# Attention on one core: the product with the values is taken at every second block of keys, and the loops are written out

## The chip, the cores and the metric

The kernel runs on one core of one Trainium2 chip. The metric is the device time of one execution in microseconds (us), smaller is better. TensorE, VectorE, ScalarE, GpSimd and SyncE are written PE, DVE, ACT, POOL and SP, as the profile writes them.

## The reference

The input is one feature map of 512 channels and 64 x 64 = 4096 positions. A group norm, three 1x1 projections, an attention of 8 heads of 64 channels whose similarity is a negative squared distance, an output projection with a residual, and then a second group norm with a convolution along the channels and a second residual:

```python
q, k, v = (to_tokens(_conv1x1(fmap, w, gain_in)) for w in (wq, wk, wv))   # (8, 4096, 64)
AA = jnp.sum(q * q, axis=-1)
qk = jnp.einsum('bid,bjd->bij', q, k)
sim = -(AA[:, :, None] + AA[:, None, :] - 2.0 * qk) * scale
attn = jax.nn.softmax(sim, axis=-1)
out = jnp.einsum('bij,bjd->bid', attn, v)
```

## The kernel before

The kernel has three stages: `projections`, `attention`, `output_and_convolution`. Only `attention` is touched. It works on tiles of one pair of heads by 512 queries: 4 pairs by 8 chunks of queries are 32 tiles. Within a tile the 4096 keys are 32 blocks of 128 (`jt`), taken in 8 steps of 4 blocks.

For a block of keys, `score` (L623) issues four terms, each a matmul for each of the two heads. A head has 64 channels, so one head's matmul uses rows 0 to 63 of the PE array and the other's rows 64 to 127, and they run as a pair. ACT turns the scores of a block into 128x1024 exponentials in one instruction (`exponentials`, L727), into one of 16 slots of `probs`. The scores have two places in PSUM, so the scores of block `jt` wait for the exponentials of block `jt - 2`.

`times_v` (L639) multiplies the exponentials of a block by the values: two matmuls of fp32, one for each head, that use all 128 rows and one half of the columns each; the profile shows them as four matmul instructions with `128*64` in their form, where the scores have `64*128`. A step issues the four `times_v` of the four blocks of the step before, after all its scores. They wait only for exponentials that are 4 to 7 blocks old.

The softmax needs the row maximum ahead of the exponentials. For the next tile (for chunk 0, the tile after that), `maximum_pair` (L604) issues one coarse score matmul per head and block of keys, into a ring of 3 PSUM banks (`ring`, `RING = 3`); DVE adds a column and takes the running maximum with one instruction for each (L767, L766 for the first block). A pair takes two banks. `bank_free` (L593) makes each of the two wait until the reader of the use three back is done (`max_read`), so the second pair of a burst waits for the reader of the first bank of the first pair. There is one pair for each block of keys, so 8 DVE instructions for each step.

At the end of step 6 DVE turns the running maximum and reduces it (`row_maxima`, L789 and L794). In step 7, ahead of the tenth term, PE turns it once more (`turn_maxima`, L620) into a bank of the ring, DVE copies it (`copy_maxima`, L803), and SP sends it by two small DMAs to the row of `q_ext` that the fourth score term of the next tile reads.

The sum over the exponentials (the denominator) is taken by POOL: of every 16 blocks, POOL adds ten (L886), and six are added by DMAs that POOL issues (L895, L900), each of which waits for the one before. In step 1 of the next tile DVE adds the two partial sums (`sum_denominators`, L811), at the end of step 2 PE sums over the partitions (`denominators`, L645, in the form of `times_v`), ACT copies (`copy_denominators`, after block 11), DVE inverts it in two pieces of 256 columns at the ends of steps 3 and 4 (`invert`, L820), and POOL normalises. ACT copies the product with the values out of PSUM (`copy_out`, L734) in the next tile, after block 4; PE waits for it (`out_copied`) ahead of the tile's first `times_v`.

On PE and DVE, tiles 0 to 2 and the last three are written out, and the 26 tiles between them are 13 turns of a loop over two tiles (`Fori`, L703, L857). ACT writes out two tiles and loops over the other 30. POOL and SP are written out throughout.

Of the kernel before, what the change touches and what calls it, by code (L numbers as in the profile page):

```python
# [38 lines left out]
P = 128  # L39
CT = C // P  # L40
CH = 512
# [17 lines left out]
MAXIMA_BEFORE = (4, 8, 12)  # L59
# [356 lines left out]
def attention(nc, ident_d, q_s, k_s, v_s, aa_s, aa_full_s, o_s):  # L416

    with ExitStack() as ctx:
# [79 lines left out]
        def _(sp):  # L498
# [35 lines left out]
            sp.wait_ge(k_ext_set, 3)  # L534
# [3 lines left out]
            def load_r(tile):  # L538

                slot = tile % 2  # L540
                sp.wait_ge(r_copied, tile + 1)
                for h in range(2):
                    sp.dma_start(q_ext[h * D:h * D + 1, slot, :].rearrange("o (b n) -> o b n", n=32).bitcast(F32),
                                 r_row[QB // 2 * h:QB // 2 * (h + 1), slot, :].bitcast(F32)
                                 ).then_inc(r_loaded[slot], 16)

            def store(tile):
                sp.wait_ge(normalised, tile + 1)
                sp.dma_start(o_s[tile, :, :], out_norm[:, tile % 2, :]).then_inc(out_stored[tile % 2], 16)

            sp.wait_ge(q_ext_set, 3)
            load_r(0)
            for tile in range(TILES):
                pair, t = divmod(tile, NCH)
                slot = tile % 2
                sp.wait_ge(scores_ready, JT * tile + 1)
# [6 lines left out]
                if t == NCH - 2 and pair + 1 < HEADS // 2:  # L563

                    for c in range(NCH):
                        sp.wait_ge(max_read, taken_through(tile + 1, c, 3, 1))
                        load_k_max(pair + 1, c)
                if t == NCH - 1 and pair + 1 < HEADS // 2:
                    for c in range(NCH):
                        if c == NCH - 2:  # L570
                            load_r(tile + 1)
                        sp.wait_ge(scores_ready, JT * tile + 4 * (c + 1))
                        sp.wait_ge(probs_used, JT * tile + 4 * (c + 1))
# [5 lines left out]
            for s in range(2):  # L579
                sp.wait_ge(out_stored[s], 16 * TILES // 2)  # L580

        @block.tensor
        def _(pe):
            pe.wait_ge(consts_loaded, 16)
            pe.wait_ge(ones_set, 1)
# [7 lines left out]
            def bank_free(tile, use, start):  # L593

                before = use - RING
                if before == DEN_USE:
                    if not start:
                        pe.wait_ge(den_copied, tile)
                elif before == TURN_USE:
                    pe.wait_ge(r_copied, tile + 2)  # L600
# [3 lines left out]
            def maximum_pair(tile, slot, c, s, start):  # L604

                if s == 0:
                    ahead = tile + 1 if c else tile + 2
                    if c == 0:
                        pe.wait_ge(qm_loaded[slot], 16 * QM_DMAS * (ahead // 2 + 1))
                    pe.wait_ge(km_loaded[c], 16 * KM_DMAS * (ahead // NCH + 1))  # L610
# [5 lines left out]
            def turn_maxima(tile, chunk_ahead=True):  # L616
                pe.wait_ge(r_ready, tile + 1)
# [5 lines left out]
            def score(tile, slot, jt, term, start):  # L623
                if term == 0 and not (start and jt < 2):
                    pe.wait_ge(probs_ready, JT * tile + jt - 1)
                if term == 3 and jt == 0:
                    pe.wait_ge(r_loaded[slot], 32 * (tile // 2 + 1))
# [10 lines left out]
            def times_v(tile, jt):  # L638
                pe.wait_ge(probs_ready, JT * tile + jt + 1)  # L639
# [5 lines left out]
            def denominators(tile, last_tile=False):  # L645
                pe.wait_ge(den_summed, tile + 1)
# [7 lines left out]
            def attend(tile, slot, start=False, ahead=2):  # L654


                pe.wait_ge(qab_loaded[slot], 16 * QAB_DMAS * (tile // 2 + 1))
                for step in range(STEPS):
                    pe.wait_ge(kab_loaded[step], 16 * KAB_DMAS * (tile // NCH + 1))
# [23 lines left out]
            pe.wait_ge(qm_loaded[0], 16 * QM_DMAS)  # L683
            for c in range(NCH):
                pe.wait_ge(km_loaded[c], 16 * KM_DMAS)
                for s in range(4):
                    i = 4 * c + s
                    if i >= 2:
                        pe.wait_ge(first_read, 2 * (i - 1))
                    for h in range(2):  # L690
                        maximum(0, c, s, h, scores[:, i % 2, h, :]).then_inc(first_ready, 1)
            pe.wait_ge(qm_loaded[1], 16 * QM_DMAS)
# [18 lines left out]
            pe.wait_ge(den_copied, TILES - 1)  # L711
# [3 lines left out]
        def _(act):  # L715
            def exponentials(tile, jt, start):
                act.wait_ge(scores_ready, JT * tile + jt + 1)
                if not (start and jt < PSLOTS):

                    act.wait_ge(probs_used, JT * tile + jt - PSLOTS + 1)  # L720
                    before = tile if jt >= PSLOTS else tile - 1
                    j = (jt - PSLOTS) % JT
                    if j in POOL_JTS:
                        act.wait_ge(pool_added, POOL_OPS * before + pool_ops_through(j))
                    else:
                        act.wait_ge(dma_added, 16 * (len(DMA_JTS) * before + DMA_JTS.index(j) + 1))
# [3 lines left out]
            def copy_out(tile, first=False):  # L730
                act.wait_ge(probs_used, JT * (tile + 1))
                if not first:
                    act.wait_ge(normalised, tile)
                nc.scalar.copy(out_raw[:, :], out_ps[:, :]).then_inc(out_copied, 1)  # L734

            def copy_denominators(tile):
                act.wait_ge(den_ready, tile + 1)
                wait(act, den_inverted, 2 * tile)
# [9 lines left out]

            attend(0, start=True)
            attend(1)  # L750
            with act.Fori(0, TILES - 2, 1) as k:
                attend(k + 2)
# [4 lines left out]
        def _(dve):  # L757
# [12 lines left out]
            def maxima(ahead, c, blocks=range(4)):  # L770

                for s in blocks:
                    for h in range(2):
                        taken = taken_through(ahead, c, s, h)
                        dve.wait_ge(max_ready, taken)
                        if c == 0 and s == 0:
                            dve.wait_ge(max_turned, ahead)
                        else:
                            dve.wait_ge(max_read, taken - 2)
                        maximum(c, s, h, ring[:, use_of(c, s, h) % RING, :]).then_inc(max_read, 1)  # L780

            def row_maxima(tile, first=False):

                if first:
                    dve.wait_ge(first_read, UNITS)
                else:
                    dve.wait_ge(max_read, UNITS * tile)
                    dve.wait_ge(r_ready, tile)
                nc.vector.transpose(run_turned[:, :, :].rearrange("p h n -> p (h n)"),  # L789
                                    run_max[:, :, :].rearrange("p h n -> p (h n)")).then_inc(max_turned, 1)  # L790
                dve.wait_ge(max_turned, tile + 1)
                if not first:
                    dve.wait_ge(r_turned, tile)
# [4 lines left out]
            def copy_maxima(tile, half):  # L798

                slot = half[1]  # L800
                dve.wait_ge(r_turned, tile + 1)
                dve.wait_ge(r_loaded[slot], 32 * half[0])
# [4 lines left out]
            def sum_denominators(tile, slot):  # L807
                dve.wait_ge(dma_added, 16 * len(DMA_JTS) * (tile + 1))
                dve.wait_ge(pool_added, POOL_OPS * (tile + 1))
                dve.wait_ge(den_ready, tile)  # L810
                nc.vector.tensor_tensor(den_sum[:, :, :], den_dma[:, slot, :, :], den_pool[:, slot, :, :],  # L811
                                        ALU.add).then_inc(den_summed, 1)
                dve.wait_ge(den_summed, tile + 1)

            def invert(tile, part):
                if part == 0:
                    dve.wait_ge(den_copied, tile + 1)
                    dve.wait_ge(normalised, tile)
# [470 lines left out]
```

## Time and profile before

| | |
|---|---|
| Time, median of 3 runs | 2940.29 us (2940.21 to 2947.28) |
| The profiled execution's own time | 2938.41 us |
| Span of the profiled execution | 2936.6 us |
| PE busy | 2796.1 us (95%) |
| DVE busy | 1872.1 us (64%) |
| POOL busy | 1907.6 us (65%) |
| ACT busy | 1248.1 us (43%) |
| Granted TensorE clock, mean | 0.982 |

The span is the time from the first to the last instruction, and the profiled execution's own time lies 1.8 us above it. Matmuls overlap, and a matmul counts as busy from its start to a modelled end, so 95% does not say that PE works at its peak. The starts of instructions are measured; gaps between starts are what can be added up. The attention stage lies between about 380 and 2772 us.

### The profile page before, as it was taken

The numbers are of one execution on the slowest core, as the hardware profiler recorded it, in microseconds if no ns is written. First come the engines' busy times: TensorE is split into PE (matmuls) and PEld (weight loads), VectorE is DVE, ScalarE is ACT, GpSimd is POOL, SyncE is SP. The second block draws the span as 40 slices with busy tenths as digits, with TensorE's granted clock in tenths as the row PEclk, the third lists the DMA queues.
The fourth block names the chain that finished last, engine by engine and source line by source line (L and its number), as shares of the span: only waits on it lengthen the run. The fifth ranks groups of instructions, "written<-read, shape, count | busy, mean of one in ns | idle before, by whom it ended". The sixth has DMA issues, their size and how long they took to land. (4 is left out here: it accounts for less than half of the span.)

```text
span 2936.6 us, 50822 instructions
## 1 busy us (share of the span) xinstructions
PE 2796.1 (95%) x16420; PEld 1553.3 (53%) x16420; DVE 1872.1 (64%) x2601; ACT 1248.1 (43%) x1378; POOL 1907.6 (65%) x1085
## 2 busy tenths in 40 slices
PE   4999689999999999999999999999999999999797
PEld 3888445555455555454555454545554545555385
DVE  6332576666676666666666666666666666674267
ACT  2444134444444444444444444444444444444313
POOL 1111257777777777777777777777777777777503
PEclk9999789999999999999999999999999999999898
DMA  5444634444466644444556444445664444444543
GB/s 215 152 155 154 194 81 93 101 101 101 98 125 146 146 100 102 96 101 102 123 137 156 98 101 100 101 96 116 138 167 101 101 97 101 104 95 91 142 168 115
DMA packets 178978, 353.06 MB, mean 120 GB/s; under 512 B 47651, under 2 KB 64609, under 8 KB 177697
## 3 DMA queue, kind: packets, MB, share of 16 engines
q0 software_dynamic: 55296, 201.35, 34.2%
q1 hardware_dynamic: 123424, 148.31, 15.7%
q8 instruction: 158, 2.59, 0.4%
q14 instruction: 100, 0.81, 0.1%
HBM read 89.03 MB, written 59.11 MB: 50 GB/s over the span
## 5 line engine op out<-in xcount | busy, mean ns | idle before, releaser
L767 DVE SCALAR_TENSOR_TENSOR p_run_max<-p_ring,p_aa_col,p_run_max 128x512 f32<-128x512 f32 x1922 | 1316.9, 747 | 683.6 <-PE p_ring L590 674.6
L727 ACT ACTIVATE p_probs<-p_scores 128x1024 f32<-128x1024 f32 x1024 | 1050.2, 1027 | 1229.5 <-PE p_scores L633 1170.1
L886 POOL TENSOR_TENSOR p_den_pool<-p_den_pool,p_probs 128x1024 f32<-128x1024 f32 x576 | 1446.6, 2511 | 167.8 <-ACT p_probs L727 135.5
L641 PE MATMUL p_out<-p_probs,p_v 128*64 128x512 f32 x4096 | 935.5, 599 | 0.0
L633 PE MATMUL p_scores<-p_q_hl,p_k_hl 64*128 64x512 f32 x6144 | 921.3, 401 | 9.8 <-issue 6.7
L633 PEld LDWEIGHTS p_scores<-p_q_hl,p_k_hl 64*128 64x128 f32 x6144 | 560.4, 185 | 303.5 <-issue 219.7
L641 PEld LDWEIGHTS p_out<-p_probs,p_v 128*64 128x64 f32 x4096 | 271.3, 136 | 503.7 <-issue 498.0
L590 PE MATMUL p_ring<-p_q_max,p_k_max 64*128 64x512 f32 x1984 | 472.6, 469 | 29.1 <-DVE p_run_max L767 13.2
L895 POOL DMA_DIRECT2D p_den_dma<-p_probs x352 | 308.9, 878 | 257.6 <-DMA p_den_dma<-p_probs 203.5
L633 PE MATMUL p_scores<-p_q_ext,p_k_ext 64*128 64x512 f32 x2048 | 408.0, 390 | 0.0
L590 PEld LDWEIGHTS p_ring<-p_q_max,p_k_max 64*128 64x128 f32 x1984 | 192.3, 184 | 303.7 <-DVE p_run_max L767 253.9
L633 PEld LDWEIGHTS p_scores<-p_q_ext,p_k_ext 64*128 64x128 f32 x2048 | 197.7, 185 | 41.3
L357 POOL TENSOR_TENSOR p_sq_lo<-p_v_and_sq,p_sq_hi 128x512 fp32r<-128x512 f32 x32 | 41.3, 1290 | 231.3 <-ACT p_sq_hi L269 231.3
L328 DVE SCALAR_TENSOR_TENSOR p_qk_st<-p_acc,p_qk_st 128x512 fp32r<-128x512 f32 x64 | 44.2, 691 | 156.0 <-ACT p_sq_hi L269 125.2
L820 DVE RECIPROCAL p_den_inv<-p_den_raw 128x256 f32<-128x256 f32 x64 | 111.3, 1742 | 25.0 <-ACT p_den_raw L739 25.0
L886 POOL TENSOR_TENSOR p_den_pool<-p_probs 128x1024 f32<-128x1024 f32 x32 | 75.8, 2367 | 68.2 <-ACT p_probs L727 68.1
L390 PE MATMUL p_acc<-p_xn_hi,p_w_hi 128*128 128x512 f32 x256 | 100.8, 394 | 10.0 <-DVE p_xn_lo L316 8.9
L390 PE MATMUL p_acc<-p_xn_hi,p_w_lo 128*128 128x512 f32 x256 | 100.5, 393 | 0.0
L390 PE MATMUL p_acc<-p_xn_lo,p_w_hi 128*128 128x512 f32 x256 | 100.5, 393 | 0.0
L900 POOL DMA_DIRECT2D p_den_dma<-p_probs x32 | 19.2, 599 | 113.4 <-ACT p_probs L727 103.8
L811 DVE TENSOR_TENSOR p_den_sum<-p_den_dma,p_den_pool 128x1024 f32<-128x1024 f32 x32 | 53.0, 1657 | 51.4 <-DMA p_den_dma<-p_probs 51.4
L1166 POOL TENSOR_SCALAR p_o_raw<-p_y,p_mean 128x512 f32<-128x512 f32 x8 | 15.1, 1890 | 102.4 <-DVE p_minus_mean L1121 102.4
(115 smaller groups left out, 1538.6 us busy)
## 6 DMA issues: line engine op xcount, KB each, us to landing
p_den_dma<-p_probs POOLq DMA_DIRECT2D x384, 512.0 KB, 4.5
q_scratch<-p_qk_st SPq DMA_DIRECT2D x32, 512.0 KB, 2.8
k_scratch<-p_qk_st SPq DMA_DIRECT2D x32, 512.0 KB, 2.8
p_q_hl<-q_scratch SPq DMA_DIRECT2D x32, 512.0 KB, 4.9
p_k_hl<-k_scratch SPq DMA_DIRECT2D x32, 512.0 KB
p_x<-x_in SPq DMA_DIRECT2D x8, 1024.0 KB, 12.2
v_scratch<-p_v_and_sq SPq DMA_DIRECT2D x32, 256.0 KB, 2.3
p_q_max<-q_scratch SPq DMA_DIRECT2D x32, 256.0 KB, 3.6
```

The lines of the kernel that those rows point to most:

```text
L328: nc.vector.scalar_tensor_tensor(out=qk_st[:, kind, 1, :], in0=acc[:, (3 * m + kind) % 4, :], scalar=GAIN, in1=qk_st[:, kind, 0, :].bitcas ...
L357: nc.gpsimd.tensor_tensor(sq_lo[:, m % 2, :], sq[:, m % 2, :], sq_hi[:, m % 2, :].bitcast(F32), ALU.subtract).then_inc(sq_lo_done, 1)
L390: last = nc.tensor.matmul(acc[:, p % 4, :], stationary, moving, start=(i == 0), stop=(i == 3 * CT - 1))
L590: return nc.tensor.matmul(out, k_max[rows, jt * P:(jt + 1) * P], q_max[rows, slot, :], start=True, stop=True)
L633: last = nc.tensor.matmul(scores[:, jt % 2, h, :], weight, moving, start=(term == 0), stop=(term == 3))
L641: last = nc.tensor.matmul(out_ps[h * D:(h + 1) * D, :], v_sb[:, jt, h * D:(h + 1) * D], probs[:, jt % PSLOTS, h, :], start=(jt == 0), stop ...
L727: nc.scalar.activation(probs[:, jt % PSLOTS, :, :], scores[:, jt % 2, :, :], ACT.Exp, scale=0.25).then_inc(probs_ready, 1)
L767: return nc.vector.scalar_tensor_tensor(out=run_max[:, h, :], in0=scored, scalar=own, in1=run_max[:, h, :], op0=ALU.add, op1=ALU.max)
L811: nc.vector.tensor_tensor(den_sum[:, :, :], den_dma[:, slot, :, :], den_pool[:, slot, :, :], ALU.add).then_inc(den_summed, 1)
L820: nc.vector.reciprocal(den_inv[:, cols], den_raw[:, cols]).then_inc(den_inverted, 1)
L886: nc.gpsimd.tensor_tensor(den_pool[:, slot, :, :], before, probs[:, jt % PSLOTS, :, :], ALU.add).then_inc(pool_added, 1)
L895: nc.gpsimd.dma_start(den_dma[:, slot, :, :], probs[:, jt % PSLOTS, :, :], accum_op=ALU.add).then_inc(dma_added, 16)
```

## The change

The order of the instructions in a tile changes on PE and DVE, and all loops of the stage are written out.

- On PE, `times_v` comes two blocks at a time, after the second and after the fourth block of each step, instead of four after the fourth. The places of `maximum_pair` (one behind each block's scores), of `turn_maxima` and of `denominators` (end of step 2) stay.
- On DVE, the maxima of a step come as two halves of two blocks. `invert` is four pieces of 128 columns, one behind each half of steps 3 and 4. `sum_denominators` stays behind the last maxima of step 1, `row_maxima` behind the last of step 6. In step 7 `copy_maxima` stands ahead of the second half, as before.
- On ACT, `copy_out` follows block 3 instead of block 4. On POOL, `normalise` waits for four pieces.
- `Fori` is gone on PE, ACT and DVE: all 32 tiles are written out. Waits go through `wait`, which leaves out a wait for a count of zero or less; otherwise they are the same.

```diff
-MAXIMA_BEFORE = (4, 8, 12)
@@ PE, attend
-                    for i in range(4 * STEP):
-                        if step == STEPS - 1 and i == TURN_BEFORE and ahead:
-                            turn_maxima(tile + 1, chunk_ahead=(ahead == 2))
-                        if maxima and i in MAXIMA_BEFORE:
-                            maximum_pair(tile, 1 - slot if chunk else slot, chunk, MAXIMA_BEFORE.index(i), start)
-                        score(tile, slot, STEP * step + i // 4, i % 4, start)
-                    if maxima:
-                        maximum_pair(tile, 1 - slot if chunk else slot, chunk, 3, start)
-
-                    if step == 0 and not start:
-                        for jt in range(JT - STEP, JT):
-                            times_v(tile - 1, jt)
-                    if step == 1 and not start:
-                        pe.wait_ge(out_copied, tile)
-                    if step >= 1:
-                        for jt in range(STEP * (step - 1), STEP * step):
-                            times_v(tile, jt)
+                    for jt in range(STEP):
+                        for term in range(4):
+                            if step == STEPS - 1 and 4 * jt + term == TURN_BEFORE and ahead:
+                                turn_maxima(tile + 1, chunk_ahead=(ahead == 2))
+                            score(tile, slot, STEP * step + jt, term, start)
+                        if maxima:
+                            maximum_pair(tile, 1 - slot if chunk else slot, chunk, jt, start)
+                        if jt % 2 == 0:
+                            continue
+
+                        if step == 0 and not start:
+                            for back in (jt - 1, jt):
+                                times_v(tile - 1, JT - STEP + back)
+                        if step == 1 and jt == 1 and not start:
+                            wait(pe, out_copied, tile)
+                        if step >= 1:
+                            for back in (jt - 1, jt):
+                                times_v(tile, STEP * (step - 1) + back)
@@ PE (and in the same way ACT and DVE)
-            attend(0, 0, start=True)
-            attend(1, 1)
-            attend(2, 0)
-            with pe.Fori(0, (TILES - 6) // 2, 1) as k:
-                attend(2 * k + 3, 1)
-                attend(2 * k + 4, 0)
-            attend(TILES - 3, 1)
-            attend(TILES - 2, 0, ahead=1)
-            attend(TILES - 1, 1, ahead=0)
+            for tile in range(TILES):
+                attend(tile, tile % 2, start=(tile == 0), ahead=min(2, TILES - 1 - tile))
@@ ACT
-                    if jt == STEP and not start:
+                    if jt == STEP - 1 and not start:
                         copy_out(tile - 1)
@@ DVE, attend
-                    if chunk and ahead:
-                        maxima(tile + 1, chunk)
-                    if step == STEPS - 2 and ahead:
-                        row_maxima(tile + 1)
-                    if step == STEPS - 1 and ahead:
-                        if ahead == 2:
-                            maxima(tile + 2, 0, range(0, 2))
-                        copy_maxima(tile + 1, after)
-                        if ahead == 2:
-                            maxima(tile + 2, 0, range(2, 4))
-
-                    if step == 1 and not start:
-                        sum_denominators(tile - 1, 1 - slot)
-                    if step in (3, 4) and not start:
-                        invert(tile - 1, step - 3)
+                    for half in range(2):
+                        if step == STEPS - 1 and half == 1 and ahead:
+                            copy_maxima(tile + 1, after)
+                        if ahead >= (1 if chunk else 2):
+                            maxima(tile + 1 if chunk else tile + 2, chunk, (2 * half, 2 * half + 1))
+                        if step == STEPS - 2 and half == 1 and ahead:
+                            row_maxima(tile + 1)
+                        if step == 1 and half == 1 and not start:
+                            sum_denominators(tile - 1, 1 - slot)
+                        if step in (3, 4) and not start:
+                            invert(tile - 1, 2 * (step - 3) + half)
@@ DVE, invert
-                cols = slice(part * CH // 2, (part + 1) * CH // 2)
+                cols = slice(part * P, (part + 1) * P)
```

## Rows read from the trace of the kernel before

**Rows 1.** The page: span and busy time of PE.
```profile
span 2936.6 us, 50822 instructions
PE 2796.1 (95%) x16420; PEld 1553.3 (53%) x16420; DVE 1872.1 (64%) x2601; ACT 1248.1 (43%) x1378; POOL 1907.6 (65%) x1085
```

**Rows 2.** The page's costliest groups: busy us, mean ns, idle before.
```profile
L886 POOL TENSOR_TENSOR p_den_pool<-p_den_pool,p_probs 128x1024 f32<-128x1024 f32 x576 | 1446.6, 2511 | 167.8 <-ACT p_probs L727 135.5
...
L895 POOL DMA_DIRECT2D p_den_dma<-p_probs x352 | 308.9, 878 | 257.6 <-DMA p_den_dma<-p_probs 203.5
...
L820 DVE RECIPROCAL p_den_inv<-p_den_raw 128x256 f32<-128x256 f32 x64 | 111.3, 1742 | 25.0 <-ACT p_den_raw L739 25.0
```

**Rows 3.** Timeline of DVE: one denominator sum per tile; start us, us.
```profile
469.57 1.36 DVE L811 TENSOR_TENSOR p_den_sum<-p_den_dma,p_den_pool 128x1024 f32<-128x1024 f32 x1
...
544.58 1.50 DVE L811 TENSOR_TENSOR p_den_sum<-p_den_dma,p_den_pool 128x1024 f32<-128x1024 f32 x1
...
2631.07 1.53 DVE L811 TENSOR_TENSOR p_den_sum<-p_den_dma,p_den_pool 128x1024 f32<-128x1024 f32 x1
```

**Rows 4.** Timeline of PE, a step inside the loop.
```profile
1507.95 0.96 PE L633 MATMUL p_scores<-p_q_hl,p_k_hl 64*128 64x512 f32 x6
...
1510.22 0.51 PE L590 MATMUL p_ring<-p_q_max,p_k_max 64*128 64x512 f32 x2
...
1511.57 0.50 PE L590 MATMUL p_ring<-p_q_max,p_k_max 64*128 64x512 f32 x2
...
1516.93 0.97 PE L633 MATMUL p_scores<-p_q_hl,p_k_hl 64*128 64x512 f32 x6
```

**Rows 5.** Timeline of PE, step 0 of tile 29, which is written out.
```profile
2539.91 0.96 PE L633 MATMUL p_scores<-p_q_hl,p_k_hl 64*128 64x512 f32 x6
...
2540.95 0.39 PE L590 MATMUL p_ring<-p_q_max,p_k_max 64*128 64x512 f32 x2
2541.18 0.84 PE L633 MATMUL p_scores<-p_q_hl,p_k_hl 64*128 64x512 f32 x6
...
2542.27 0.50 PE L590 MATMUL p_ring<-p_q_max,p_k_max 64*128 64x512 f32 x2
...
2543.68 0.50 PE L590 MATMUL p_ring<-p_q_max,p_k_max 64*128 64x512 f32 x2
...
2545.08 0.49 PE L590 MATMUL p_ring<-p_q_max,p_k_max 64*128 64x512 f32 x2
2545.51 3.65 PE L641 MATMUL p_out<-p_probs,p_v 128*64 128x512 f32 x16
2549.09 0.50 PE L633 MATMUL p_scores<-p_q_hl,p_k_hl 64*128 64x512 f32 x2
```

**Rows 6.** Timeline of PE's weight loads in the same step's values.
```profile
2545.50 0.20 PEld L641 LDWEIGHTS p_out<-p_probs,p_v 128*64 128x64 f32 x4 [0.24 <-issue]
2545.99 0.14 PEld L641 LDWEIGHTS p_out<-p_probs,p_v 128*64 128x64 f32 x2 [0.28 <-issue]
2546.42 0.14 PEld L641 LDWEIGHTS p_out<-p_probs,p_v 128*64 128x64 f32 x2 [0.29 <-issue]
```

**Rows 7.** Timeline of DVE: row maxima of the tile before, maxima of the same step.
```profile
2528.26 1.25 DVE L789 STREAM_TRANSPOSE p_run_turned<-p_run_max 128x1024 f32<-128x1024 f32 x1
2529.54 1.22 DVE L794 TENSOR_REDUCE p_part_max<-p_run_turned 128x32 f32<-128x1024 f32 x1
...
2541.38 5.61 DVE L767 SCALAR_TENSOR_TENSOR p_run_max<-p_ring,p_aa_col,p_run_max 128x512 f32<-128x512 f32 x8 [3.53 <-PE p_ring L590]
```

**Rows 8.** Timeline of PE around the turn in step 7.
```profile
2532.89 0.40 PE L633 MATMUL p_scores<-p_q_hl,p_k_hl 64*128 64x512 f32 x2
...
2533.56 0.74 PE L633 MATMUL p_scores<-p_q_hl,p_k_hl 64*128 64x512 f32 x4
```

**Rows 9.** Timeline of PE behind a turn of the loop.
```profile
1500.00 0.50 PE L590 MATMUL p_ring<-p_q_max,p_k_max 64*128 64x512 f32 x2 [2.28 <-issue]
```

**Rows 10.** The instructions of `p_r_row`: the DMAs to the next tile's `q_ext`.
```profile
DMA to landing us min/median/max: 1.6/1.7/3.4
```

More of the change, by code:

```diff
@@ L533, in _ @@
             load_q(0, 0, 0)
-            sp.wait_ge(k_ext_set, 3)
+            wait(sp, k_ext_set, 3)
             for c in range(NCH):
@@ L540, in load_r @@
                 slot = tile % 2
-                sp.wait_ge(r_copied, tile + 1)
+                wait(sp, r_copied, tile + 1)
                 for h in range(2):
@@ L547, in store @@
             def store(tile):
-                sp.wait_ge(normalised, tile + 1)
+                wait(sp, normalised, tile + 1)
                 sp.dma_start(o_s[tile, :, :], out_norm[:, tile % 2, :]).then_inc(out_stored[tile % 2], 16)
-            sp.wait_ge(q_ext_set, 3)
+            wait(sp, q_ext_set, 3)
             load_r(0)
@@ L555, in _ @@
                 slot = tile % 2
-                sp.wait_ge(scores_ready, JT * tile + 1)
+                wait(sp, scores_ready, JT * tile + 1)
                 if tile + 2 < TILES:
@@ L565, in _ @@
                     for c in range(NCH):
-                        sp.wait_ge(max_read, taken_through(tile + 1, c, 3, 1))
+                        wait(sp, max_read, taken_through(tile + 1, c, 3, 1))
                         load_k_max(pair + 1, c)
@@ L571, in _ @@
                             load_r(tile + 1)
-                        sp.wait_ge(scores_ready, JT * tile + 4 * (c + 1))
-                        sp.wait_ge(probs_used, JT * tile + 4 * (c + 1))
+                        wait(sp, scores_ready, JT * tile + 4 * (c + 1))
+                        wait(sp, probs_used, JT * tile + 4 * (c + 1))
                         load_k_and_v(pair + 1, c)
@@ L597, in bank_free @@
                     if not start:
-                        pe.wait_ge(den_copied, tile)
+                        wait(pe, den_copied, tile)
                 elif before == TURN_USE:
-                    pe.wait_ge(r_copied, tile + 2)
+                    wait(pe, r_copied, tile + 2)
                 else:
@@ L608, in maximum_pair @@
                     if c == 0:
-                        pe.wait_ge(qm_loaded[slot], 16 * QM_DMAS * (ahead // 2 + 1))
-                    pe.wait_ge(km_loaded[c], 16 * KM_DMAS * (ahead // NCH + 1))
+                        wait(pe, qm_loaded[slot], 16 * QM_DMAS * (ahead // 2 + 1))
+                    wait(pe, km_loaded[c], 16 * KM_DMAS * (ahead // NCH + 1))
                 for h in range(2):
@@ L616, in turn_maxima @@
             def turn_maxima(tile, chunk_ahead=True):
-                pe.wait_ge(r_ready, tile + 1)
+                wait(pe, r_ready, tile + 1)
                 if chunk_ahead:
@@ L638, in times_v @@
             def times_v(tile, jt):
-                pe.wait_ge(probs_ready, JT * tile + jt + 1)
+                wait(pe, probs_ready, JT * tile + jt + 1)
                 for h in range(2):
@@ L645, in denominators @@
             def denominators(tile, last_tile=False):
-                pe.wait_ge(den_summed, tile + 1)
+                wait(pe, den_summed, tile + 1)
                 if not last_tile:
@@ L747, in attend @@
                         copy_denominators(tile - 1)
[L749 to L752, printed above, removed]
+            for tile in range(TILES):
+                attend(tile, start=(tile == 0))
             copy_out(TILES - 1)
@@ L774, in maxima @@
                         taken = taken_through(ahead, c, s, h)
-                        dve.wait_ge(max_ready, taken)
+                        wait(dve, max_ready, taken)
                         if c == 0 and s == 0:
-                            dve.wait_ge(max_turned, ahead)
+                            wait(dve, max_turned, ahead)
                         else:
-                            dve.wait_ge(max_read, taken - 2)
+                            wait(dve, max_read, taken - 2)
                         maximum(c, s, h, ring[:, use_of(c, s, h) % RING, :]).then_inc(max_read, 1)
@@ L800, in copy_maxima @@
                 slot = half[1]
-                dve.wait_ge(r_turned, tile + 1)
-                dve.wait_ge(r_loaded[slot], 32 * half[0])
+                wait(dve, r_turned, tile + 1)
+                wait(dve, r_loaded[slot], 32 * half[0])
                 nc.vector.tensor_reduce(r_row[:, slot, :],
@@ L853, in _ @@
             maxima(1, 0, range(2, 4))
-            attend(0, 0, start=True)
-            attend(0, 1)
-            attend(1, 0)
-            with dve.Fori(0, (TILES - 6) // 2, 1) as k:
-                attend(k + 1, 1)
-                attend(k + 2, 0)
-            attend(TILES // 2 - 2, 1)
-            attend(TILES // 2 - 1, 0, ahead=1)
-            attend(TILES // 2 - 1, 1, ahead=0)
+            for tile in range(TILES):
+                attend(tile // 2, tile % 2, start=(tile == 0), ahead=min(2, TILES - 1 - tile))
             sum_denominators(TILES - 1, 1)
-            for part in range(2):
+            for part in range(4):
                 invert(TILES - 1, part)
@@ L880, in add @@
                 slot = tile % 2
-                pool.wait_ge(probs_ready, JT * tile + jt + 1)
+                wait(pool, probs_ready, JT * tile + jt + 1)
                 wait(pool, pool_added, POOL_OPS * tile + k - 1)
@@ L903, in normalise @@
                 slot = tile % 2
-                pool.wait_ge(den_inverted, 2 * (tile + 1))
-                pool.wait_ge(out_copied, tile + 1)
+                wait(pool, den_inverted, 4 * (tile + 1))
+                wait(pool, out_copied, tile + 1)
                 wait(pool, out_stored[slot], 16 * (tile // 2))
```

74 lines of the change are left out of this document (37 added, 37 removed).

## The prediction

> **What bounds the kernel now.** I read the page first. PE is busy 95% of the span [rows 1], but a matmul counts until its modelled end, so this only says that PE's order of starts sets the time. What the reader is to see in the timeline is where a start comes later than the matmul ahead of it asks for.
>
> Second, the length of a tile. DVE sums the denominators once in each tile, so the starts of that instruction are a clock. From the one that runs in tile 1 to the one in tile 30 there are 30 of them, over 29 tiles: 2631.07 - 469.57 = 2161.5 us, 74.53 us each [rows 3].
>
> Third, PE's own timeline of one step. A step inside the loop takes 1516.93 - 1507.95 = 8.98 us [rows 4], a step in a tile that is written out 2549.09 - 2539.91 = 9.18 us [rows 5]. Both have the same work; they differ in the distance from one pair of maxima to the next, 1.35 us in the loop [rows 4] and 1.41 and 1.40 us written out [rows 5].
>
> The written-out step, gap by gap [rows 5]: first scores to first maxima 1.04, first to second maxima 1.32, second to third 1.41, third to fourth 1.40, fourth maxima to the values 0.43, the 16 instructions of the values 3.58. Sum 9.18.
>
> Now which of these gaps is PE's own. A pair takes 0.23 us, as from 2540.95 to 2541.18 [rows 5]. Four score pairs and one pair of maxima would be 1.15 us at most. So 1.41 is a wait, and DVE is its source: its 8 instructions take 5.61 us without a pause, 1.40 for two [rows 7]. The ring is what couples them. DVE starts on the first maxima at 2541.38, 0.43 after they start; the second pair needs the bank that this instruction reads, and comes 2542.27 - 2541.38 = 0.89 later. So even the second pair of a burst is late: unheld it would come 4 x 0.23 + 0.23 = 1.15 after the first, not 1.32. In the 3.58 us of the values DVE has nothing from the ring and idles: 3.53 us ahead of its burst [rows 7]. That is what the change goes after.
>
> ACT and POOL do not set the time. ACT is busy for 43% of the span, DVE for 64% [rows 1]. POOL has per tile 18 + 1 adds of about 2.51 us, 12 issues of about 0.88 and a normalisation; with the 203.5 us over 32 tiles that it waits for its DMAs [rows 2] that is about 47.7 + 10.5 + 1.3 + 6.4 = 66 us (the normalisation taken at half an add, as its operands have half the columns). It would bound a tile below 66 us, and not one of 73.
>
> **The change, part by part.**
>
> *The new half-step on PE.* It is: scores, maxima, scores, maxima, four pairs of value instructions. The first gaps are those with which every step begins already: 1.04 and 1.32 [rows 5]. The second cannot shorten, since the second pair still needs the bank that DVE reads 0.43 after the first pair starts, and `RING` stays 3. Then 0.43 to the values. Their pairs start at 2545.50, 2545.99 and 2546.42 [rows 6]: 0.49 for the first, 0.43 for each other. With eight pairs and 3.58 in all, the last takes 3.58 - 0.49 - 6 x 0.43 = 0.51 until the next scores. Four pairs take 0.49 + 2 x 0.43 + 0.51 = 1.86. So a half-step is 1.04 + 1.32 + 0.43 + 1.86 = 4.65 and a step 9.30 us; with the third digit kept, 9.31.
>
> Against the written-out step this removes two gaps of 1.41 and 1.40 that DVE paced, and adds a second 1.04, 1.32 and 0.43 and 0.14 of values: +2.93 - 2.81 = +0.12 to 0.13. Nearly all of the stall is given back to the change between the two forms of matmul. Its price for one round, from the rows: 0.43 instead of 0.23 into the values, 0.49 instead of 0.43 behind their first pair, 0.51 instead of 0.43 out of them, and about 0.11 behind the first scores, whose 1.04 is four pairs (0.92) and 0.12: together 0.46 us. Eight more rounds per tile are 3.7 us.
>
> The Trainium skill bears on this (TensorEngine Tiling (Array Packing), section Key Properties): changing the tiling mode, not just the tile, drains TensorE. By that rule a second change per step costs; whoever overlooks it gets 9.31 - 0.46 = 8.85 us for a step, and a faster kernel. The trace agrees with the rule, at about 0.46 us for one round.
>
> *DVE's pieces.* In a half-step DVE starts at 1.04 + 0.43 = 1.47 and is done with four maxima 2 x 1.40 later at 4.27; its next begins at 4.65 + 1.47 = 6.12. So 1.85 us are free. A quarter of the inversion is 0.87 by half of 1.742 [rows 2]; bounds are that and the full 1.74 (if the cost did not shrink at all), and both fit; I take 0.9. The sum of the denominators takes 1.36 to 1.53 [rows 3] and fits too, with 0.3 us to spare; uncovered it would cost its overhang, in one step per tile. I take nothing for both.
>
> *Row maxima at the end of step 6* do not fit: 2529.54 + 1.22 - 2528.26 = 2.50 us [rows 7]. They start at about 4.3 and end at 6.8, 0.7 behind 6.12, and the second pair of the next half-step waits for what comes after. +0.7 us per tile. Before, the values hid them (3.58 us).
>
> *The turn* costs its own switch wherever it stands: 2533.56 - 2532.89 = 0.67 instead of 0.23 [rows 8], +0.44. Before, the turn and what it moved cost 75.0 - 8 x 9.18 - 0.86 = 0.7 us in a written-out tile, where 75.0 is 544.58 - 469.57 [rows 3] and 0.86 are the two pairs in the form of the values that `denominators` adds.
>
> *Out to the next tile.* `copy_maxima` feeds SP's two DMAs, 1.7 us to landing [rows 10]. Behind the turn PE still has 0.34, three score pairs and a pair of maxima (0.9), another half burst (1.3 at most), 0.43 and 1.86 of values, and the three terms ahead of the one that needs the row (0.8): 5.6 us against about 0.5 for DVE, 1.2 for two issues and 1.7: covered by 2 us. `copy_out` behind block 3 waits for the last values, and stands in ACT's queue ahead of block 4, whose scores come 1 us later: no cost. Nothing new stands ahead of SP's or POOL's waits, and they have time.
>
> *A tile then:* 8 x 9.31 + 0.86 + 0.7 + 0.44 = 76.5 us.
>
> *The loops.* Behind each turn of the loop PE stands still, 2.28 us in one case [rows 9]. Two tiles in the loop are 16 x 8.98 + 2 x (0.86 + 0.66) = 146.7; the mean of 74.53 makes them about 149, so a turn costs on average 2.2 us. That goes, 13 times: -28 us. Being written out costs +0.2 on each of some 208 steps: +42 us. Alone, writing out would so bring 29 x (75.0 - 74.53) = +13 us. I see no stall for instructions in the tiles that are already written out: 75.0 is accounted for by its steps.
>
> The Trainium skill says (Runtime: NRT & Kernel Launch, section Instruction fetch mechanics) that a taken branch makes the sequencer wait for a fetch, and that kernels prefer to be unrolled. The trace agrees on the stall; by the rule alone the removal of the loops would bring -28 us, by the rows of the written-out steps +13.
>
> **The sum.** 29 tiles at 76.5 are 2219 us against 2161.5: +57.9 with the digits kept. Tile 0 (no values in its step 0) adds 1.4 and tile 30 1.5; tile 31 has no maxima and does not change. 2938.4 + 60.8 = 2999 for the profiled execution, whose own time lies 1.9 us under the median. I predict 3000 us, 2% slower. No change would be within 0.3%, about what a measurement of this kernel can tell.
>
> **The rivals.**
>
> - *The switch is cheaper than I read it* (other side). For it: its four parts are differences of 0.06 to 0.2 us, and part may be latency that four value pairs hide otherwise. Against: the same gaps stand in every step. If it cost nothing, a tile is 76.5 - 3.7 = 72.8 us, and the time 2938 - 50 - 2 = about 2886. It decides from 9.31 - (76.5 - 74.53) / 8 = 9.06 us per step, when a round costs 0.21 instead of 0.46. The same side is reached if the ring does not hold the second pair (1.15 for 1.32): a step is 8.97, a tile 73.8, the time about 2917. Against that: DVE's start and the bank order are as now. Together 9%.
> - *Written-out steps keep the loop's pace.* The second pair comes 1.23 behind the first, since the loop's pair stands at 1510.22, 2.27 behind the scores [rows 4], and 1.04 of it is the first gap. A step is 9.13, a tile 75.1, the time about 2956. Against: tiles 1 and 29 show otherwise. 8%.
> - *DVE's pieces overhang.* If each of the five (four inversions and the sum) delayed the next maxima by 0.3 us, a tile is 1.5 us longer: 3045. For it: only 0.3 us to spare for the sum. 9%.
> - *Fetching the instructions stalls PE* now that 32 tiles are written out, say one stall as large as the one of rows 9 in each tile: 3000 + 32 x 2.2 = about 3070. Against: tiles 1, 2 and 29 show none. 4%.
> - *The interleave does nothing*, as DVE was no bound: then only writing out counts, 2938 + 13 = 2951, 0.4% slower. Against: the 1.40 of both engines. 2%.
>
> **How the numbers follow.** My forecast has 68%, with a range of its own of 2985 to 3015 (0.5 us per tile either way for the row maxima, the turn and the sum). The range of 8 in 10 takes in the loop's pace and half of the overhang: 2950 to 3025. Faster 9%, same 3% (the edge of the first two rivals), slower 88%.
>
> **What would show it.** In the profile of the changed kernel: PE's starts in an ordinary half-step at 0, 1.04, 2.36, 2.79 and 4.65; the values in groups of 8 instructions; the sums of the denominators 76.5 us apart with no difference between odd and even tiles; DVE idle in two pieces of about 1.85 us; the half-step behind the row maxima 0.7 longer. A first gap below 1.04, or values that leave in less than 1.86, would make it wrong towards faster; an idle PE with "issue" in the middle of a tile towards slower.

## The result: 3% slower, 1% more than forecast

| | before | changed |
|---|---|---|
| Time, median | 2940.25 us (2939.56 to 2947.28) | 3027.24 us (3025.01 to 3028.45) |
| Span of the profiled execution | 2936.6 us | 3026.7 us |
| Granted TensorE clock, mean | 0.982 | 0.983 |

The ratio is 1.0295 (1.0281 to 1.0309). The direction was forecast, with a time of 3000 us; the measured time lies 27 us above that and 2 us above the range. Where do the 27 us come from?

First PE's timeline of the changed kernel, in the place of [rows 5]: two half-steps of step 1 of a tile and the first of step 2 (start us, us).

```profile
696.50 0.96 PE L632 MATMUL p_scores<-p_q_hl,p_k_hl 64*128 64x512 f32 x6
...
697.53 0.39 PE L589 MATMUL p_ring<-p_q_max,p_k_max 64*128 64x512 f32 x2
...
698.86 0.50 PE L589 MATMUL p_ring<-p_q_max,p_k_max 64*128 64x512 f32 x2
699.29 1.94 PE L640 MATMUL p_out<-p_probs,p_v 128*64 128x512 f32 x8
701.16 0.96 PE L632 MATMUL p_scores<-p_q_hl,p_k_hl 64*128 64x512 f32 x6
...
705.82 0.97 PE L632 MATMUL p_scores<-p_q_hl,p_k_hl 64*128 64x512 f32 x6
...
706.85 0.40 PE L589 MATMUL p_ring<-p_q_max,p_k_max 64*128 64x512 f32 x2
...
709.06 0.51 PE L589 MATMUL p_ring<-p_q_max,p_k_max 64*128 64x512 f32 x2 [0.90 <-DVE p_run_max L758]
709.49 1.94 PE L640 MATMUL p_out<-p_probs,p_v 128*64 128x512 f32 x8
711.36 0.50 PE L632 MATMUL p_scores<-p_q_hl,p_k_hl 64*128 64x512 f32 x2
```

The ordinary half-steps are those of the forecast: starts at 0, 1.03, 2.36, 2.79 and 4.66. The third is not: its second pair comes 2.21 behind the first, and it takes 711.36 - 705.82 = 5.54 us. It is the half-step behind the sum of the denominators, which DVE takes at the end of step 1. DVE and POOL at that moment:

```profile
702.62 2.81 DVE L758 SCALAR_TENSOR_TENSOR p_run_max<-p_ring,p_aa_col,p_run_max 128x512 f32<-128x512 f32 x4 [1.84 <-PE p_ring L589]
705.35 2.77 DVE L802 TENSOR_TENSOR p_den_sum<-p_den_dma,p_den_pool 128x1024 f32<-128x1024 f32 x1
708.16 2.81 DVE L758 SCALAR_TENSOR_TENSOR p_run_max<-p_ring,p_aa_col,p_run_max 128x512 f32<-128x512 f32 x4
```
```profile
704.66 2.37 POOL L865 TENSOR_TENSOR p_den_pool<-p_den_pool,p_probs 128x1024 f32<-128x1024 f32 x1
```

The sum takes 2.77 us and not the 1.36 to 1.53 of [rows 3]. It ends 1.09 us after POOL's add (704.66 + 2.37 = 707.03; 705.35 + 2.77 = 708.12), and the next maxima start at 708.16 instead of at 706.85 + 0.43 = 707.28. 0.88 us are lost. The sum is as long in nearly every tile:

```profile
L802 DVE TENSOR_TENSOR p_den_sum<-p_den_dma,p_den_pool x32: 1224/2762/3715, 473.2 to 2850.3; 128x1024 f32<-128x1024 f32 x32
```

(minimum, median and maximum in ns, first and last start). From the first of these sums to the thirtieth, whose rows follow, 29 tiles take 2721.25 - 473.24 = 2248.0 us, 77.52 each. The row maxima (L780, L785) overhang too, as forecast: the second of them ends at 677.66 + 1.22 = 678.88, and the maxima that wait for it start beside its end, at 678.79.

```profile
473.24 2.75 DVE L802 TENSOR_TENSOR p_den_sum<-p_den_dma,p_den_pool 128x1024 f32<-128x1024 f32 x1
...
2721.25 2.77 DVE L802 TENSOR_TENSOR p_den_sum<-p_den_dma,p_den_pool 128x1024 f32<-128x1024 f32 x1
```
```profile
677.66 1.22 DVE L785 TENSOR_REDUCE p_part_max<-p_run_turned 128x32 f32<-128x1024 f32 x1
678.79 1.40 DVE L757 TENSOR_SCALAR p_run_max<-p_ring,p_aa_col 128x512 f32<-128x512 f32 x2
```

On PE this is step 7, whose second half holds the turn:

```profile
676.73 0.97 PE L632 MATMUL p_scores<-p_q_hl,p_k_hl 64*128 64x512 f32 x6
...
679.68 0.50 PE L589 MATMUL p_ring<-p_q_max,p_k_max 64*128 64x512 f32 x2 [0.59 <-DVE p_run_max L757]
...
681.98 0.50 PE L632 MATMUL p_scores<-p_q_hl,p_k_hl 64*128 64x512 f32 x2
...
687.18 0.96 PE L632 MATMUL p_scores<-p_q_hl,p_k_hl 64*128 64x512 f32 x6
```

The half-steps take 5.25 and 5.20 us, 0.59 and 0.54 more than an ordinary one of 4.66.

The trace of the kernel before has the same law. All its sums, then the sum in one tile and POOL's adds beside it:

```profile
L811 DVE TENSOR_TENSOR p_den_sum<-p_den_dma,p_den_pool x32: 1224/1690/2141, 469.6 to 2761.7; 128x1024 f32<-128x1024 f32 x32
```
```profile
841.32 2.14 DVE L811 TENSOR_TENSOR p_den_sum<-p_den_dma,p_den_pool 128x1024 f32<-128x1024 f32 x1
```
```profile
837.18 5.19 POOL L886 TENSOR_TENSOR p_den_pool<-p_den_pool,p_probs 128x1024 f32<-128x1024 f32 x2
```

841.32 + 2.14 = 843.46, and 837.18 + 5.19 = 842.37: again 1.09 behind POOL. So the sum has no fixed duration. It takes 1.22 us where POOL adds nothing (the last two tiles), and otherwise it ends 1.08 to 1.10 us behind the add that POOL has under way, in all 30 other tiles of both kernels. Before, it began with 0.28 to 1.06 us of that add left, and it was hidden behind 3.58 us of values. In the changed kernel 1.67 to 1.70 us are left (2.4 to 2.6 in three tiles), and only 1.86 us of values stand over it.

The Trainium skill states this mechanism (SBUF — State Buffer, section Who interferes with whom): a VectorE instruction with two SBUF inputs contends with a GpSimd instruction that reads SBUF, and the one that is later is held until the other ends. The trace agrees, with 1.09 us after the end of the add in both kernels, 0.13 less than the 1.22 us that the sum takes alone.

### The profile page after: what moved, and what is told of

It is laid out like the page before. It is cut to its first block and busy times, and to the rows that moved or that the text cites. A ratio compares the mean times of both kernels' runs of the same rounds, so it can differ in the third digit from the quotient of the medians.

```text
span 3026.7 us, 45536 instructions
## 1 busy us (share of the span) xinstructions
PE 2861.0 (95%) x16420; PEld 1547.5 (51%) x16420; DVE 1947.3 (64%) x2665; ACT 1253.9 (41%) x1378; POOL 1899.3 (63%) x1085
## 5 line engine op out<-in xcount | busy, mean ns | idle before, releaser
L758 DVE SCALAR_TENSOR_TENSOR p_run_max<-p_ring,p_aa_col,p_run_max 128x512 f32<-128x512 f32 x1922 | 1352.1, 746 | 692.6 <-PE p_ring L589 691.5
L865 POOL TENSOR_TENSOR p_den_pool<-p_den_pool,p_probs 128x1024 f32<-128x1024 f32 x576 | 1406.4, 2442 | 265.0 <-ACT p_probs L720 237.0
L640 PE MATMUL p_out<-p_probs,p_v 128*64 128x512 f32 x4096 | 992.5, 605 | 0.0
L632 PE MATMUL p_scores<-p_q_hl,p_k_hl 64*128 64x512 f32 x6144 | 938.6, 408 | 0.0
L632 PEld LDWEIGHTS p_scores<-p_q_hl,p_k_hl 64*128 64x128 f32 x6144 | 541.3, 185 | 504.2 <-issue 412.6
L589 PE MATMUL p_ring<-p_q_max,p_k_max 64*128 64x512 f32 x1984 | 445.5, 438 | 62.7 <-DVE p_run_max L758 31.2
L640 PEld LDWEIGHTS p_out<-p_probs,p_v 128*64 128x64 f32 x4096 | 248.6, 136 | 420.6 <-issue 408.3
L589 PEld LDWEIGHTS p_ring<-p_q_max,p_k_max 64*128 64x128 f32 x1984 | 200.7, 184 | 282.4 <-DVE p_run_max L758 198.5
L811 DVE RECIPROCAL p_den_inv<-p_den_raw 128x128 f32<-128x128 f32 x128 | 119.8, 940 | 21.6 <-ACT p_den_raw L732 21.6
L802 DVE TENSOR_TENSOR p_den_sum<-p_den_dma,p_den_pool 128x1024 f32<-128x1024 f32 x32 | 87.8, 2745 | 51.8 <-DMA p_den_dma<-p_probs 51.8
L879 POOL DMA_DIRECT2D p_den_dma<-p_probs x32 | 19.2, 599 | 111.8 <-ACT p_probs L720 73.1
```

Source lines behind the costliest of these rows:

```text
L589: return nc.tensor.matmul(out, k_max[rows, jt * P:(jt + 1) * P], q_max[rows, slot, :], start=True, stop=True)
L632: last = nc.tensor.matmul(scores[:, jt % 2, h, :], weight, moving, start=(term == 0), stop=(term == 3))
L640: last = nc.tensor.matmul(out_ps[h * D:(h + 1) * D, :], v_sb[:, jt, h * D:(h + 1) * D], probs[:, jt % PSLOTS, h, :], start=(jt == 0), stop ...
L758: return nc.vector.scalar_tensor_tensor(out=run_max[:, h, :], in0=scored, scalar=own, in1=run_max[:, h, :], op0=ALU.add, op1=ALU.max)
L865: nc.gpsimd.tensor_tensor(den_pool[:, slot, :, :], before, probs[:, jt % PSLOTS, :, :], ALU.add).then_inc(pool_added, 1)
```

## The experiments

All times are medians of 3 rounds beside runs of the kernel before (2939.5 for the first four, 2940.6 for the next four, 2941.6 for the last).

### Only the loops written out

The order of the kernel before; `Fori` replaced as in the change.

```diff
-            with pe.Fori(0, (TILES - 6) // 2, 1) as k:
-                attend(2 * k + 3, 1)
-                attend(2 * k + 4, 0)
+            for tile in range(TILES):
+                attend(tile, tile % 2, start=(tile == 0), ahead=min(2, TILES - 1 - tile))
```

> Only the loops are written out; the order of the kernel before is kept. By the rows of the written-out tiles each ordinary step takes 9.18 us (8.98 in the loop), the stalls behind the turns of the loop are gone, and a tile takes 75.0 us instead of 74.53: about +13 us against the kernel before, 2953, ratio 1.004 to 1.005. Rival: the stalls behind the loop's turns are the larger term and the slow pace belongs to the edges of the stage: then about -28 us, ratio 0.990.

Measured: 2953.15 us, ratio 1.0045 (1.003 to 1.0059), as expected. The slow pace of written-out steps costs more than the stalls of the loop.

### The changed kernel with its loops put back

`Fori` stands on PE, ACT and DVE as in the kernel before; the order within a tile is that of the change.

> The changed kernel with the loops of the kernel before put back. If the pace of a written-out burst is what the loops avoid, the second maxima stand 1.23 us behind the first instead of 1.32, a half-step takes 4.56 to 4.57 us instead of 4.66, a tile 1.4 us less, and each of 13 turns gives back 2.2 us of stall: 3027 - 39 + 28 = about 3016, ratio 1.026 to the kernel before. Rival: the interleave is slow only because it is written out; then the time falls under 2950.

Measured: 3036.24 us, ratio 1.0327 (1.031 to 1.0345), 20 us above the expectation. Its PE, an ordinary half-step and the one behind the sum:

```profile
700.19 0.96 PE L632 MATMUL p_scores<-p_q_hl,p_k_hl 64*128 64x512 f32 x6
...
701.22 0.39 PE L589 MATMUL p_ring<-p_q_max,p_k_max 64*128 64x512 f32 x2
...
702.46 0.50 PE L589 MATMUL p_ring<-p_q_max,p_k_max 64*128 64x512 f32 x2
702.89 1.94 PE L640 MATMUL p_out<-p_probs,p_v 128*64 128x512 f32 x8
704.75 0.97 PE L632 MATMUL p_scores<-p_q_hl,p_k_hl 64*128 64x512 f32 x6
...
708.35 0.49 PE L589 MATMUL p_ring<-p_q_max,p_k_max 64*128 64x512 f32 x2 [1.26 <-DVE p_run_max L767]
708.78 1.94 PE L640 MATMUL p_out<-p_probs,p_v 128*64 128x512 f32 x8
710.64 0.96 PE L632 MATMUL p_scores<-p_q_hl,p_k_hl 64*128 64x512 f32 x6
```

The pace is as expected: 1.24 from pair to pair and 4.56 for the half-step. The half-step behind the sum takes 5.89 us, where 5.54 less the gain in pace would be 5.45, since at this pace the sum meets POOL's add at another point:

```profile
L811 DVE TENSOR_TENSOR p_den_sum<-p_den_dma,p_den_pool x32: 1226/3026/3437, 473.1 to 2855.2; 128x1024 f32<-128x1024 f32 x32
```

That is 0.44 us in each of 26 looped tiles, 11 to 12 of the 20 us. By the starts of the sums, a looped tile with a turn takes 2.45 us more than one without (78.98 against 76.53), where 2.2 were expected: 3 us more. About 5 us stay open. The interleave is slow with or without loops.

### The sum half a step earlier

```diff
-                        if step == 1 and half == 1 and not start:
+                        if step == 1 and half == 0 and not start:
                             sum_denominators(tile - 1, 1 - slot)
```

> The changed kernel with the sum of the denominators on VectorE one half-step earlier (after the first half of step 1), nothing else. Theory A: this instruction reads two SBUF operands and stands until the add that GpSimd has under way ends, and then takes 1.1 us; in the changed kernel 1.67 us of an add are left when it begins (2.76 in all), one half-step earlier it begins 1.8 us into an add with 0.6 us left, so it takes 1.7 us, fits the 1.85 us that are free, and the half-step of 5.53 us falls to 4.66: a tile of 76.5 us, about 3000 us, ratio 1.020. Theory B: the instruction is slow for what it reads (the sums just landed by DMA) or for the values that PE multiplies beside it: then it takes 2.7 us there as well and the time stays at 3027.

Measured: 2999.57 us, ratio 1.020 (1.0183 to 1.0218), as theory A has it. DVE, PE and POOL of this kernel:

```profile
700.10 1.62 DVE L802 TENSOR_TENSOR p_den_sum<-p_den_dma,p_den_pool 128x1024 f32<-128x1024 f32 x1
702.10 2.81 DVE L758 SCALAR_TENSOR_TENSOR p_run_max<-p_ring,p_aa_col,p_run_max 128x512 f32<-128x512 f32 x4 [0.38 <-DVE p_den_sum L802]
```
```profile
705.30 0.96 PE L632 MATMUL p_scores<-p_q_hl,p_k_hl 64*128 64x512 f32 x6
...
709.96 0.97 PE L632 MATMUL p_scores<-p_q_hl,p_k_hl 64*128 64x512 f32 x6
```
```profile
698.26 5.71 POOL L865 TENSOR_TENSOR p_den_pool<-p_den_pool,p_probs 128x1024 f32<-128x1024 f32 x2 [1.46 <-ACT p_probs L720]
```

The same instruction on the same data takes 1.62 instead of 2.77 us, because it meets POOL elsewhere, and the half-step that took 5.54 takes 4.66 (709.96 - 705.30). The sum goes ahead of POOL's second add: the two adds take 5.71 us together, where two take 4.91 elsewhere in the changed kernel. So the delay goes the other way too. Theory B is out.

### The sum on GpSimd

```diff
-                        if step == 1 and half == 1 and not start:
-                            sum_denominators(tile - 1, 1 - slot)
@@ POOL, behind the DMA of block 0
+                    if jt == SUM_AFTER and tile:
+                        sum_denominators(tile - 1)
```

> The changed kernel with the sum of the denominators on GpSimd, behind its first DMA of the next tile, instead of on VectorE. GpSimd has about 66 us of work in a tile of 77, and gets 2.4 more. Theory A (VectorE's sum waits for GpSimd's add and overhangs the free time by 0.87 us in each tile): the half-step of 5.53 us becomes 4.66, a tile 76.5 us, about 3000 us, ratio 1.020. Theory B (the 0.87 us are the cost of denominators on PE, in step 2, and not of the sum): still 77.4 us per tile and 3027.

Measured: 2998.75 us, ratio 1.020 (1.0183 to 1.0217). With the sum gone from DVE the 28 us are gone, and what is left is the forecast. `denominators` stands on PE as before, so theory B is out here as well.

### One wait instead of two

Written out, the order of the kernel before. Where one of the two banks last held the denominators or the turned maxima, both waits stay.

```diff
-                for h in range(2):
-                    bank_free(tile, use_of(c, s, h), start)
+                banks = [use_of(c, s, h) for h in range(2)]
+                if all(use - RING not in (DEN_USE, TURN_USE) for use in banks):
+                    banks = banks[1:]
+                for use in banks:
+                    bank_free(tile, use, start)
```

> The order of the kernel before, written out (2953), and ahead of a pair of maxima PE waits only for the reader of the later of the two banks, where it waited for both one after the other (the count of the later implies the earlier). Theory: the slow pace of written-out bursts (1.40 us from pair to pair, against 1.35 in the loop) is the second wait, 0.08 us behind the first, on a chain that decides; with it gone a step takes 8.97 us, a tile 73.3, about 2902 us, ratio 0.987 to the kernel before. Rival: the pace is another property of written-out code; then nothing changes: 2953, ratio 1.0045.

Measured: 2904.65 us, ratio 0.9878 (0.9862 to 0.9895): faster than both kernels, and 48.5 us less than the same code with two waits. PE:

```profile
638.24 0.39 PE L590 MATMUL p_ring<-p_q_max,p_k_max 64*128 64x512 f32 x2
...
639.47 0.50 PE L590 MATMUL p_ring<-p_q_max,p_k_max 64*128 64x512 f32 x2
...
640.81 0.50 PE L590 MATMUL p_ring<-p_q_max,p_k_max 64*128 64x512 f32 x2
...
642.15 0.49 PE L590 MATMUL p_ring<-p_q_max,p_k_max 64*128 64x512 f32 x2
642.58 3.65 PE L644 MATMUL p_out<-p_probs,p_v 128*64 128x512 f32 x16
646.16 0.97 PE L636 MATMUL p_scores<-p_q_hl,p_k_hl 64*128 64x512 f32 x6
```

From pair to pair it takes 1.34 us (1.23 to the second pair), the pace of the loop [rows 4], where [rows 5] have 1.40 (and 1.32). The pace of written-out steps is thus the pace of the second wait. No run takes the wait out of the looped kernel, which has both waits and keeps the fast pace.

### One wait, values at every eighth block

```diff
-                    if step >= 1:
-                        for jt in range(STEP * (step - 1), STEP * step):
+                    if step in (2, 4, 6):
+                        for jt in range(STEP * (step - 2), STEP * step):
                             times_v(tile, jt)
```

The last eight of a tile follow after step 0 of the next; the sum stands behind step 0, both inversions behind step 4.

> The same, and the values are taken at every eighth block instead of every fourth (after steps 0, 2, 4, 6). Theory: a round of changes between the two forms of matmul costs 0.46 us; four rounds fewer per tile save 1.8, while the pairs at the start of a burst that are not fully held by VectorE (1.04 and 1.23 instead of 1.35) are had half as often: in all 17.8 us for two steps instead of 17.94, a tile 72.7 us, about 2884 us, ratio 0.981. Rival: VectorE's pace decides alone and longer bursts only lose: then it is slower than the kernel with fours and one wait.

Measured: 2908.92 us, ratio 0.9892 (0.9875 to 0.9908), 25 us above the theory and 4 above the fours. PE at the start of a tile:

```profile
668.14 0.89 PE L636 MATMUL p_scores<-p_q_hl,p_k_hl 64*128 64x512 f32 x6
670.45 0.50 PE L636 MATMUL p_scores<-p_q_ext,p_k_ext 64*128 64x512 f32 x2 [1.42 <-DMA p_q_ext<-p_r_row]
```

Neither theory named this: with no values behind step 7, the transfer of the row maxima is no longer covered. From one `denominators` on PE to the next, eight of the tiles take 74.3 to 76.6 us, together 16 us above the rest. A tile without the stall takes 73.0, where the fours take 73.4: the longer groups do gain, if less than the theory's 72.7, and the stalls hide it.

### Halves with one wait

The kernel with the sum half a step earlier, and the single wait.

> The changed kernel with the sum of the denominators half a step earlier (2999.6), and the single wait. The second pair of each half-step follows 1.23 instead of 1.32 behind the first: a half-step of 4.57, a tile 1.4 us less: about 2956, ratio 1.006 to the kernel before. Rival (the wait costs nothing): 3000.

Measured: 2962.21 us, ratio 1.0076 (1.0059 to 1.0092). The wait is worth 37 us here, against 44 expected. At the same pace the halves are 58 us slower than the fours (2904.65).

### Values at every block

> The changed kernel with the sum on GpSimd (2998.8), and the values after every block instead of every second. Theory (a fixed price for each change of form, paid in latency that nothing hides): a block takes 1.04 to its maxima, 0.43 to the values, 0.49 + 0.51 for two pairs of them: 2.47 us, a step 9.88 instead of 9.31, and the row maxima overhang by 1.4 us instead of 0.7: a tile about 81.7 us, 3150 to 3165 us, ratio 1.07 to 1.077. Rival: the switches are cheap where no pair is held by VectorE (0.23 instead of 0.43 into the values): a block takes 2.27, a step 9.1, and the time is about 2990.

Measured: 3040.62 us, ratio 1.034 (1.0323 to 1.0358), between the two and nearer to the rival. One block on PE:

```profile
802.82 0.98 PE L633 MATMUL p_scores<-p_q_hl,p_k_hl 64*128 64x512 f32 x6
...
803.87 0.40 PE L590 MATMUL p_ring<-p_q_max,p_k_max 64*128 64x512 f32 x2
804.20 1.08 PE L641 MATMUL p_out<-p_probs,p_v 128*64 128x512 f32 x4
805.21 0.51 PE L633 MATMUL p_scores<-p_q_hl,p_k_hl 64*128 64x512 f32 x2
```

1.05 + 0.33 + 1.01 = 2.39 us. The way into the values costs 0.33 where DVE does not hold the pair ahead of it (its matmuls take 0.40), and 0.43 where it does (0.50). Of the 0.46 us of a round, 0.10 belong to the held pair, and 0.36 to the switches. The kernel with halves and the sum on GpSimd takes 2998.75: sixteen rounds more per tile cost 42 us, or 1.3 per tile, since no pair is held by DVE any more in an ordinary block. A half-step has one round of 0.46 and a second pair that comes 0.17 late (1.32 for 1.15), 0.63 in all; two blocks have two rounds of 0.36. The difference is 0.09, sixteen times per tile. A switch is paid in part by a stall that goes, and the expectation had left that out. It also put the overhang of the row maxima at 1.4 us, and the blocks of step 7 that hold it and the turn are only 0.5 to 0.6 us longer than the others.

### Eights, the last eight split

```diff
-                    if step in (2, 4, 6):
+                    if step in (2, 4):
                         for jt in range(STEP * (step - 2), STEP * step):
                             times_v(tile, jt)
+                    if step in (6, 7):
+                        for jt in range(STEP * (step - 2), STEP * (step - 1)):
+                            times_v(tile, jt)
```

At a change of heads SP sends the row maxima one chunk earlier in its order.

> The kernel with eights and one wait (2908.9), with the eight blocks of step 6 given out as four after step 6 and four after step 7. In the profile of the eights, PE stands up to 2.4 us ahead of the fourth term of a tile's first scores, for the DMA that brings the row maxima to q_ext: nothing lies between the turn in step 7 and the next tile but a burst. Theory: four blocks of values behind step 7 (3.6 us) hide this transfer again, those stalls go, and a tile takes 73.1 to 73.3 us throughout: 2892 to 2900 us, ratio 0.984 to 0.987. Rival: the stalls come from the DMA queue and stay, and the one more round per tile only adds: 2920.

Measured: 2893.77 us, ratio 0.9837 (0.982 to 0.9853). The values behind step 7 cover the transfer again: every tile but the last ones takes 73.1 us. At the three changes of heads the earlier place in SP's order can have helped; the stalls in the other tiles went with the values alone. This is the fastest version, 1.6% under the kernel before and 4.4% under the changed one.

## Why the prediction was wrong

- **The half-step: right.** 4.65 forecast, 4.66 measured, with each gap to 0.01. The stall behind DVE's pace was traded for a second round of switches.
- **Writing out: right.** +13 forecast, +13.7 measured (2953.15 - 2939.48), and separately from the rest.
- **The row maxima and the turn: right in sum, with some luck.** 0.7 and 0.44 were forecast, 0.59 and 0.54 measured: two misses of 0.1 us that cancel. Without the sum's overhang the changed kernel takes 2999 to 3000 us in both experiments that remove it, which is the forecast. A slip in the sum does not matter: 29 tiles at 76.5 are 57 us over 2161.5, not 57.9.
- **The sum of the denominators: wrong, and this is the miss.** The step that failed reads "The sum of the denominators takes 1.36 to 1.53 [rows 3] and fits too, with 0.3 us to spare ... I take nothing for both". It took a duration from the old place to a new one. Its duration is set by how much of POOL's add is left, 1.67 us at the new place; it took 2.77, overhung by 0.88, and cost 28 us (3027.24 less 2999.57 or 2998.75). The overhang of DVE's pieces was a rival with 9%, at 0.3 us for each of five; it was one piece with 0.88, and the inversions (0.94 each) cost nothing. The rows for a bound lay in the trace of before: [rows 3] show three of its shortest sums, its median is 1.69 us, which leaves half of the 0.3 us of room, and its longest, 2.14, already breaks it.
- **The price of a switch: right for this kernel, wrong in its parts.** 0.46 was read from gaps behind a held pair; unheld it is 0.36. Scores and values differ in the type of their operands too (`F32R` and plain fp32 in the kernel), and no run changes the one without the other, so what part of the price belongs to the tiling is not shown.
- **Not followed up:** in three tiles at the changes of heads the sums take 3.47 to 3.71 us, and these tiles are about 4 us longer together than others; that is part of the 28. That the second wait costs 0.06 to 0.09 us in written-out code is shown, and not explained; whether it costs anything in the loop is not known.

Of the 88 us between the two kernels, 14 are the writing out (2953.15 less 2939.48), 46 the interleave itself (2999.57 less 2953.15; by the forecast 30 tiles at 1.5), and 28 the overhang of the sum.

## What to carry to other kernels

A duration that is moved to another place is only as good as what ran beside it: where it varies in the trace, find what it ends with before it is taken along. Interleaving two kinds of work more finely pays only if the stalls removed exceed the switches added; here 2.81 us of paced gaps went from a step and 2.93 us of other gaps came. On a chain that decides, a redundant wait is worth removing: one wait was worth 1.6%, against the 3% that the whole change cost.

## What the runs showed of the hardware

Two waits of PE in a row, both on the count that DVE's maxima raise, cost 0.06 us per pair more than the later one alone (1.40 against 1.34) in written-out code, and 0.09 for the second pair (1.32 against 1.23); 48.5 us in all. DVE's addition of two SBUF tensors ended 1.09 us behind POOL's add whatever was left of that add (0.3 to 2.6 us), took 1.22 us with no add beside it, and cost POOL's next add 0.8 us when it went first. A round from scores to values and back cost 0.46 us behind a pair that DVE held and 0.36 behind one that it did not.
